# A depthwise 3x3 convolution whose 128-pixel blocks end with each image, with the edge products apart

## The edit

An image now takes 3200 pixels (25 blocks) instead of 3256 (25.4 blocks), so no block holds pixels of two images, and a channel has 32 x 25 = 800 blocks instead of 814. The halves no longer cut the line in the middle: half 0 takes the first 12 blocks of each image (384 columns a channel), half 1 the last 13 (416 columns). Operands of the products and the output of the eviction become patterns of 32 runs, one for each image. One input block of each image lies half in the neighbouring image. Of that block only the 64 pixels of the own image are multiplied, in products of their own over 32 columns and 64 rows (the first block of the image in half 0, the last in half 1). The other blocks on that side make products of 32 x 11 or 32 x 12 columns. A half has 12 large products and behind them, for all three channels, the 6 edge products.

```diff
-HALF = -(-B * (H + 1) * ROW // (2 * P))
-OUT_BLOCKS = 2 * HALF
-IMAGE = OUT_BLOCKS * P // B
+BLOCKS = -(-H * ROW // P)
+IMAGE = BLOCKS * P
+OUT_BLOCKS = B * BLOCKS
+SPLIT = 0, BLOCKS // 2, BLOCKS
...
+                some = slice(SPLIT[h], SPLIT[h + 1])
+                wide = SPLIT[h + 1] - SPLIT[h]
                 nc.scalar.activation(
-                    ob[:, t % OB, :].rearrange("p (c n) -> p c n", c=CH)[:, :, h * HALF:(h + 1) * HALF],
-                    sums[:, h, :, 0:HALF], ACT.Copy).then_inc(evicted, 1)
+                    ob[:, t % OB, :].rearrange("p (c b k) -> p c b k", c=CH, k=BLOCKS)[:, :, :, some],
+                    sums[:, h, :, 0:B * wide].rearrange("p c (b k) -> p c b k", k=wide),
+                    ACT.Copy).then_inc(evicted, 1)
...
+                wide = SPLIT[h + 1] - SPLIT[h]
+                edge_side = 1 - h
+                edge = wide - 1 if edge_side == 0 else 0
+                inner = slice(0, wide - 1) if edge_side == 0 else slice(1, wide)
+                own = slice(0, LEAD) if edge_side == 0 else slice(LEAD, P)
+
+                def total(c):
+                    return sums[:, h, c, 0:B * wide].rearrange("p (b k) -> p b k", k=wide)
+
+                def band(c, side):
+                    return bands[:, t // STEP % 2, t % STEP * CH + c, side * P:(side + 1) * P]
+
+                def images(part, c, side):
+                    first = c * OUT_BLOCKS + 1 - side
+                    return part[:, first:first + OUT_BLOCKS].rearrange("p (b k) -> p b k", k=BLOCKS)[
+                        :, :, SPLIT[h]:SPLIT[h + 1]]
+
                 for c in range(CH):
-                    for side in range(2):
-                        band = bands[:, t // STEP % 2, t % STEP * CH + c, side * P:(side + 1) * P]
-                        first = c * OUT_BLOCKS + h * HALF + 1 - side
+                    for side in (1 - edge_side, edge_side):
+                        some = inner if side == edge_side else slice(0, wide)
                         for k in range(2):
-                            last = nc.tensor.matmul(sums[:, h, c, 0:HALF], band, parts[k][:, first:first + HALF],
-                                                    start=(side == 0 and k == 0), stop=(side == 1 and k == 1))
+                            nc.tensor.matmul(total(c)[:, :, some], band(c, side), images(parts[k], c, side)[:, :, some],
+                                             start=(side != edge_side and k == 0), stop=False)
+                for c in range(CH):
+                    for k in range(2):
+                        last = nc.tensor.matmul(total(c)[:, :, edge], band(c, edge_side)[own, :],
+                                                images(parts[k], c, edge_side)[own, :, edge],
+                                                start=False, stop=(k == 1))
                 last.then_inc(sums_ready, 1)
```

More of the change, by code:

```diff
@@ L11 @@
 assert ROW + 1 <= LEAD
-HALF = -(-B * (H + 1) * ROW // (2 * P))
-OUT_BLOCKS = 2 * HALF
-IMAGE = OUT_BLOCKS * P // B
-assert IMAGE >= (H + 1) * ROW and IMAGE * B == OUT_BLOCKS * P and HALF <= 512
+BLOCKS = -(-H * ROW // P)
+IMAGE = BLOCKS * P
+OUT_BLOCKS = B * BLOCKS
+SPLIT = 0, BLOCKS // 2, BLOCKS
+assert B * (BLOCKS - BLOCKS // 2) <= 512
 CH = 3
```

## The program it belongs to

```python
def round_to_fixed(x):                       # FRAC_BITS = INT_BITS = 16
    delta = jnp.float32(2.0 ** (-FRAC_BITS))
    bound = jnp.float32(2.0 ** (INT_BITS - 1))
    q = jnp.clip(jnp.floor(x / delta) * delta, -bound, bound - 1)
    return x + jax.lax.stop_gradient(q - x)
...
xq = round_to_fixed(x)                       # x: (32, 384, 56, 56) float32
wq = round_power_of_2(weight)                # weight: (384, 1, 3, 3)
out = jax.lax.conv_general_dilated(xq, wq, window_strides=(1, 1), padding=((1, 1), (1, 1)),
                                   feature_group_count=C, dimension_numbers=('NCHW', 'OIHW', 'NCHW'))
```

## Where the time went without the edit

| | before |
|---|---|
| median of 3 executions | 778.9 us (778.87 to 779.91) |
| the profiled execution's own time | 778.64 us, span 776.8 us |
| TensorE (PE), matmul busy | 614.7 us, 79% |
| weight loads (PEld) busy | 336.4 us, 43% |
| VectorE (DVE) busy | 746.3 us, 96% |
| ScalarE (ACT) busy | 704.6 us, 91% |
| moved by DMA | 320.96 MB, mean 413 GB/s |
| granted TensorE clock, mean | 0.985 of full speed |

### Its profile

The page is one execution under the profiler, slowest core; times in us unless marked ns, Lnnn a source line. Parts: engine busy times, 40 slices in busy tenths (PEclk is TensorE's granted clock), DMA queues, the critical chain, the costliest instruction groups (busy, mean ns, idle before and its releaser), DMA issues.

```text
span 776.8 us, 9036 instructions
## 1 busy us (share of the span) xinstructions
PE 614.7 (79%) x3584; PEld 336.4 (43%) x3584; DVE 746.3 (96%) x523; ACT 704.6 (91%) x538; POOL 0.2 (0%) x4
## 2 busy tenths in 40 slices
PE   3785887788788788788788787787798787798776
PEld 1343444444444444444444444444354444354343
DVE  8899999999999999999999999999999999999992
ACT  3896999999999999999999999989999999999885
POOL 0000000000000000000000000000000000000000
PEclk9998999999999999999999999999999999999999
DMA  9999999999999999999999999999999999999976
GB/s 368 409 371 371 373 417 426 427 426 427 424 428 428 427 427 426 427 426 426 426 427 427 426 426 426 429 425 426 426 428 426 426 428 426 426 425 427 421 314 262
DMA packets 37157, 320.96 MB, mean 413 GB/s; under 512 B 4204, under 2 KB 4348, under 8 KB 4348
## 3 DMA queue, kind: packets, MB, share of 16 engines
q1 hardware_dynamic: 18516, 160.29, 49.5%
q10 hardware_dynamic: 18600, 160.10, 49.0%
HBM read 160.34 MB, written 160.04 MB: 412 GB/s over the span
## 4 chain that ended last, share of the span: by engine, by line
DVE 53%; DMA 27%; ACT 9%; issue 8%; PE 2%; ACTq 0%
DMA out_rows<-ob 27%; DVE xb L236 26%; DVE hi L229 14%; DVE xb L218 9%; ACT lo L132 4%; DVE lo L243 3%; ACT ob L140 2%; ACT xb L124 2%; PE sums L288 2%; ACT bands L152 1%; PE band_ps L272 1%; DMA ones<-ones_rows 1%; DVE wd L210 0%; ACTq L158 0%; DVE wa L202 0%
## 5 line engine op out<-in xcount | busy, mean ns | idle before, releaser
L288 PE MATMUL sums<-hi,bands 128*128 128x407 f16 x1536 | 522.8, 340 | 141.4 <-ACT ob L140 57.0
L288 PE MATMUL sums<-lo,bands 128*128 128x407 f16 x1536 | 522.1, 340 | 0.0
L236 DVE SCALAR_TENSOR_TENSOR xb<-hi,xb 128x2444 f32<-128x2444 f16 x128 | 344.3, 2690 | 0.0
L140 ACT ACTIVATE ob<-sums 128x1221 f32<-128x1221 f32 x256 | 307.4, 1201 | 37.9 <-PE sums L288 19.2
L132 ACT ACTIVATE lo<-xb 128x2444 f16<-128x2444 f32 x128 | 288.4, 2254 | 16.2 <-DVE xb L236 16.2
L288 PEld LDWEIGHTS sums<-hi,bands 128*128 128x128 f16 x1536 | 151.0, 98 | 294.6 <-DVE hi L229 95.5
L288 PEld LDWEIGHTS sums<-lo,bands 128*128 128x128 f16 x1536 | 150.9, 98 | 103.0 <-issue 4.3
L229 DVE TENSOR_SCALAR hi<-xb 128x2444 f16<-128x2444 f32 x128 | 181.8, 1420 | 8.6 <-ACT xb L124 8.6
L218 DVE TENSOR_SCALAR xb<-xb 128x2444 f32<-128x2444 f32 x103 | 146.2, 1420 | 0.3 <-DMA xb<-x_rows 0.3
L152 ACT ACTIVATE bands<-band_ps 128x768 f16<-128x768 f32 x128 | 106.0, 828 | 11.3 <-PE band_ps L272 11.3
L243 DVE TENSOR_SCALAR lo<-lo 128x2444 f16<-128x2444 f16 x128 | 100.4, 784 | 5.0 <-ACT lo L132 5.0
(11 more groups left out here) (8 smaller groups left out, 2.7 us busy)
## 6 DMA issues: line engine op xcount, KB each, us to landing
xb<-x_rows SPq DMA_DIRECT2D x128, 1222.0 KB, 19.0
out_rows<-ob ACTq DMA_DIRECT2D x128, 1221.0 KB, 18.4
w<-w_rows SPq DMA_DIRECT2D x1, 108.0 KB
ones<-ones_rows ACTq DMA_DIRECT2D x1, 54.0 KB
spread<-spread_rows ACTq DMA_DIRECT2D x1, 2.2 KB
```

The costliest lines, as they stand in the source:

```text
L140: nc.scalar.activation(ob[:, t % OB, :].rearrange("p (c n) -> p c n", c=CH)[:, :, h * HALF:(h + 1) * HALF], sums[:, h, :, 0:HALF], ACT.Cop ...
L236: nc.vector.scalar_tensor_tensor(x, hi[:, t % HB, :], -TO_HALF_GRID, x, ALU.add, ALU.subtract).then_inc(rest_ready, 1)
L288: last = nc.tensor.matmul(sums[:, h, c, 0:HALF], band, parts[k][:, first:first + HALF], start=(side == 0 and k == 0), stop=(side == 1 and ...
```

## A guess before measuring

Transfers were taken to set the total (753 us of a 776.8 us span), with VectorE also full; both give way alike, by 13 and 12 us, while TensorE's added work fits. So 778.9 - 13 = 766 us, range 760 to 774.

## Timing with the edit

Change in run time: +5.3%.

The changed kernel takes 820.8 us (median; 819.4 to 821.7) against 778.9: 1.053 times the time before, 95% interval 1.0519 to 1.0546. It is 42 us slower, where 13 us faster was forecast.

A forecast was written before the change was run, and what follows sets the result against it.

The forecast's parts named there:

- the price of the large products: On TensorE, the large products stream 9216 columns instead of 9768, taking 3.92 us a tile.
- the gain of the layout: In the transfers, about 315.4 MB remain of 320.96, or 740 us at the same rate: 13 us less.
- 60 to 100 ns on each of these products: On TensorE, twelve edge products each load 128 weight columns, adding 0.7 to 1.2 us a tile.
- it fits, mostly inside the wait: TensorE's 5.1 to 5.6 us a tile fit a period falling from about 5.9 to 5.8 us.
- the wait of 1.36 us for VectorE: TensorE's pause a tile in the kernel before, after 4.64 us of products and band building.
- The prediction's way to a slower kernel: Edge products at 150 to 173 ns make TensorE need 6.2 to 6.5 us a tile, about 820 us; chance 0.10.
- ScalarE was to shrink with the columns: ScalarE, 94.86% busy before, shrinks along with the transfers and VectorE; no size of its own given.
- a lack of loaded tiles: VectorE, 97.04% busy behind 500 us, was said to begin running short of loaded tiles there.

## Review

### Why the prediction was wrong

**The main cause.** TensorE became the engine that sets the pace. It needs 6.0 us a tile, back to back: 4.57 for the large products, 1.07 for the edge products and 0.34 for building bands. The transfers of a tile would need only about 5.8 (2.46 MB at 427 GB/s). Over 128 tiles 6.0 us are 768 us. In every fifth tile TensorE also waits for ScalarE, 17.2 us in 25 waits, 25 us pass before its first tile and 6 us after its last product: together 816 of the span's 819.9 us. Two terms, the large products' new patterns and the edge products, bring it there, and either one taken away ends the loss. Without the edge products the kernel took 766.7 us with the large products unchanged. With every edge product in place, but large products that read and write consecutive columns, it took 772.2 us.

**The step that failed: the price of the large products.** The prediction let them stream 9216 columns at the old price per column, 3.92 us a tile. They took 4.57 us: six of each kind, 0.191 + 0.173 + 0.206 + 0.192 us from start to start. The new operand consists of 32 runs (stretches of consecutive columns) of 11 to 13 columns instead of one, and half of the products also write with a gap in each run. The prediction gave neither pattern a price. The experiments showed that both have one (us from a product's start to the next one's):

| a large product of | 384 columns, half 0 | 352, half 0 (gaps in the output) | 416, half 1 | 384, half 1 (gaps) | sum of 24, us |
|---|---|---|---|---|---|
| the change | 0.191 | 0.173 | 0.206 | 0.192 | 4.57 |
| consecutive reads | 0.166 | 0.171 | 0.179 | 0.185 | 4.21 |
| consecutive reads and writes | 0.163 | 0.149 | 0.177 | 0.163 | 3.91 |

In the second and third row the large products read, or read and write, as many consecutive columns; edge products and everything else are as in the change. With both patterns gone the sum is the predicted one. Reading in runs costs 0.36 us a tile beyond what the gapped writes cost anyway, and those cost another 0.30 us. A gapped output alone makes 352 columns take 0.171 instead of 0.149 us, and a run-wise operand alone makes 384 take 0.191 instead of 0.166 us. Where both are there, the price is not their sum (0.173 us for 352).

**What costs isn't the number of runs.** In a kernel whose large products read other patterns (813.3 us), 416 columns read as 104 runs of 4 took a product 0.205 us, as with 32 runs of 13. Where all runs of a product began at the same place modulo 16 bytes, the distance followed that place, which moves by 4 bytes from one of the four buffers of an operand to the next. Runs of 12 columns (24 bytes) took 0.19 us in the first two buffers and 0.22 in the other two, runs of 11 (22 bytes) 0.16 in the first three and 0.22 in the last. That fits lines of 16 bytes if the first buffer begins on such a line: 24 bytes from byte 2 or 6 touch two lines and from 10 or 14 three, 22 bytes from 0, 4 or 8 two and from 12 three. The buffer's true place isn't in the trace, so this is a reading that fits and not shown. In the three dear cases, and in no cheap one, a line is also touched for a single column, so these figures don't tell whether the third line costs or the line with one column. It also stays open why two lines for 12 columns cost 0.19 and not the 0.163 of consecutive columns.

The Trainium skill, Advanced Engine Details and Errata, section SBUF Cachelines, tells of 16-byte lines and of a penalty where accesses change lines. The cycle over four buffers (0.19, 0.19, 0.22, 0.22 us) fits such lines. The Trainium skill, Advanced Engine Details and Errata, section PSUM Cachelines, says that an output that isn't contiguous slows matmuls. The trace agrees, with 0.171 against 0.149 us.

**Right: the gain of the layout.** The forecast of 13 us less, from 1.7% fewer bytes at the same rate, came true when the layout was changed alone (800 columns a channel, in two consecutive halves without edge products): 766.1 us, where 766 was predicted for the whole change. In the changed kernel the bytes fell likewise, to 315.65 MB, but at about 400 instead of 426 GB/s, since in the program a load waits until ScalarE has made an earlier tile's low part.

**Right in size: the edge products.** The prediction put 60 to 100 ns on each of these products of 32 columns over 64 rows, 0.7 to 1.2 us a tile. They took 1.07 us: a half's group of six lasts 0.54 us, which is 0.09 us of delay at the start, five distances of 0.04 to 0.06 us and 0.17 us until the next product starts. That is 89 ns each. But the price is not the weight load alone, as the prediction had it. With edge products over 128 rows instead of 64, the group took 0.34 us and the kernel, executed once, 786.3 instead of 820.8 us. So about a third of the group was the switch between products of 128 and of 64 rows. With 64 rows, the group's first weight load began only 0.27 us after the last large product's start; with 128 rows it began together with that product.

The Trainium skill, TensorE: Matmul & The Clock Gate, section Step-by-step: what each phase is for, says that weights are loaded ahead of running matmuls if the row groups don't conflict or the load goes to the background buffer. Between products of the same rows the trace shows that: a load begins with the product ahead, 0.17 us before its own. Where the rows change from 128 to 64, the load was not pulled ahead: it began 0.27 us after the start of the product ahead of it, when the edge product itself started.

**Wrong by consequence: "it fits, mostly inside the wait".** The predicted sum of 5.1 to 5.6 us of TensorE's work a tile became 6.0, and the wait of 1.36 us for VectorE was used up. Building bands was counted at 0.49 us, its shown length, and takes 0.34 from start to start; that hid a part of the large products' miss. The prediction's way to a slower kernel named TensorE as the pace-setter and even about 820 us, but with edge products of 150 to 173 ns each. They cost 89 ns, so that the time agreed was luck: the large products made up the rest.

**ScalarE's order, a smaller term.** In every fifth tile ScalarE does low part and shift between the two evictions, and TensorE's second half waits for that: 6.65 us from the end of one half 0 to the half 1 that may follow. This is read from the chain of the trace; no run moved that work. The stretch doesn't shrink with TensorE's work: with consecutive reads alone it took 6.66 us. So from its first product to the next tile's, such a tile took 6.74 us in both kernels, while the other four took 6.00 and 5.66 us (means over tiles 30 to 99). This accounts for the two kernels in which TensorE's own work fell under the transfers' 5.8 us a tile and which were still slower than the kernel before. With consecutive reads alone (787.8 us) the mean of all tiles was 5.87 us, and with edge products over 128 rows (786.3 us; 5.61 us, in every fifth tile 6.84) it was 5.86, where the layout alone ran at 5.67. With consecutive reads and writes, TensorE's 5.34 us leave room for the fifth tile, and the mean was 5.72. TensorE still waited for evictions there, 31.9 us in all, which may be a part of what separates 772.2 from 766.1 us; that stayed open.

**Two side steps that were off.** ScalarE was to shrink with the columns. Its busy time went from 704.6 to 707.5 us, as an eviction that writes 32 runs a channel took 1.229 us on average, and 1.182 with the layout alone, for the same number of columns. This isn't the loss, since the kernel without edge products kept these evictions and took 766.7 us. And in the kernel before, VectorE's idle 3% between 500 and 600 us were read as a lack of loaded tiles. They were three waits for ScalarE's shift, 3.0 us together; ScalarE's own waits in that stretch were mainly for stores to land (6.4 us). So the transfers did limit that stretch, through the stores and not the loads.

### What to carry to other kernels

A matmul's price per column, taken from consecutive columns, did not hold here for short runs: before an operand or an output is cut into them, measure the price of the pattern, for the read and the write each, and set the sum against the engine's slack (here 1.36 us a tile against 0.65 + 1.07). Take the mean over all tiles, waits included: 5.66 us of work a tile was still too slow where every fifth tile took 6.74. A switch between products of 128 and of 64 rows has a price too, so few switches, or full rows where the result allows them, are cheaper. Saving 1.7% of the bytes pays only as long as the engine that gets the work stays under the pace of the transfers.

### What the runs showed of the hardware

- Products of 32 columns with new weights each followed every 0.04 to 0.06 us, though each weight load shows as 0.11 us: the loads overlap.
- A change from 128 to 64 rows delayed the first product by 0.09 us, and the way back took 0.17 instead of 0.06 us.
- An output with one column in 12 or 13 left out made a product 14 to 15% longer (352 columns: 0.171 against 0.149 us; 384: 0.185 against 0.163), as much as an operand in 32 runs (384: 0.191 against 0.166 us).
- A DMA share of 1.00 doesn't show that transfers are the limit: it read 1.00 at about 400 GB/s and 1.01 at 426. The time from issue to landing tells more, in the median 19.0 us for a load before and 9.9 us after. At one load every 5.8 and 6.1 us, an estimate from these figures is that 3.3 and 1.6 loads were under way at a time. The line of the page before, then that of the page after:

```profile
xb<-x_rows SPq DMA_DIRECT2D x128, 1222.0 KB, 19.0
...
xb<-x_rows SPq DMA_DIRECT2D x128, 1201.0 KB, 9.9
```
